# Chunked linear attention with experts: two heads in one contraction, state products on 64x64 tiles, rounds written out

## What was changed

In `pv` two heads of a chunk are put on top of each other in the contraction: the scores of one lie in rows 0 to 63, those of the other in rows 64 to 127, and each matmul is 128 rows by 32 columns instead of 64 by 32, half as many of them. The values must then lie at both heights, with zeros for the other head: four transfers per sequence copy them from `v` to `vx`. `kv` and `inter` go to 64x64 tiles, four heads each, again half as many matmuls; the state has 64 columns instead of 32, masked to each head's own block. The scores go to other halves of the array's columns. The sums of squares take four matmuls of 32 columns where there was one of 128. Loads of x use four semaphores, those of the first sequences are issued earlier and those of the later ones inside the rounds. Two small operations of each layer norm go from GpSimd to ScalarE, the two evacuations of the values become one, those of both tiles' queries and keys are joined, and some tiles reuse the space of `wmod`. PSUM banks are assigned anew. The one loop becomes a list of calls for the first rounds, a loop for rounds 2 to 12, in another order on every engine and with the expert stages a round later, and a list of calls for the rest. The columns of the weights of the values and the rows of Wo are permuted on the host to fit.

```diff
-        v = two("v", [P, NT, H // 2, 3 * D])
-        kT = two("kT", [P, NT, NH, P])
+        v = two("v", [P, NT, E])
+        vx = two("vx", [P, NT, 2, 2, P])
+        kT = two("kT", [P, NT, NH, 2, C])
         q_m = two("q_m", [P, NT, NH, 2, 2, C])
         qdT = two("qdT", [P, NT, NH, 2, C])
-        kvm = sb("kvm", [P, 3, NH, 2 * D])
-        state = two("state", [P, 3, NH, 2 * D])
-        pT = two("pT", [P, NR, NH, 2, C])
-        sqr = two("sqr", [P, NH, NT * P])
+        kvm = sb("kvm", [P, 3, NH, C])
+        state = two("state", [P, 3, NH, C])
+        pT = two("pT", [P, 2, 2, NH, 2, C])
...
+            load(2)
+            load(3)
             sp.dma_start(wmod[:, :, 2 * E:], wmod_dram[:, :, 2 * E:]).then_inc(S["wmod2_loaded"], 16)
-            load(2)
+            load(4)
...
+            def spread_values(b):
+
+                if not on(b):
+                    return
+                sp.wait_ge(S["v_done"], b + 1)
+                if b >= 2:
+                    sp.wait_ge(S["pv_ps"], 2 * (b - 1))
+                else:
+                    sp.wait_ge(S["const_done"], 5)
+                for f in range(2):
+                    for j in range(2):
+                        m = j ^ f
+                        sp.dma_start(vx[b % 2][C * j:C * j + C, :, f, m], v[b % 2][C * f:C * f + C, :, m * P:(m + 1) * P]).then_inc(
+                            S[f"vx_loaded{b % 2}"], 16)
...
+            for i in range(2, 13):
+                spread_values(i)
+                load(i + 8)
+                store(i - 8)
+                experts_gate(i - 6)
+                attention_gate(i - 1)
...
-                for c in (0, 1, 2):
-                    f = slice(C * (c % 2), C * (c % 2) + C)
+                for cs in ((0, 1), (2,)):
                     for n in range(NH):
-                        for r in range(NR):
-                            h = 8 * n + 2 * r
-                            lhsT = kd[b % 2][f, c // 2, h:h + 2, :].rearrange("p h d -> p (h d)")
-                            at = (c // 2 * NH + n) * 2 * D
-                            last = mm(kv_ps[c % 2][32 * r:32 * r + 32, at:at + 2 * D], lhsT, heads(b, c, n, r))
+                        for x in range(2):
+                            for c in cs:
+                                t, f = c // 2, c % 2
+                                h = 8 * n + 4 * x
+                                at = (t * NH + n) * C
+                                lhsT = kd[b % 2][C * f:C * f + C, t, h:h + 4, :].rearrange("p h d -> p (h d)")
+                                rhs = v[b % 2][C * f:C * f + C, t].rearrange("p (m d n r x) -> p n r x m d", m=2, n=NH, r=2, x=2)
+                                last = mm(kv_ps[f][C * x:C * x + C, at:at + C], lhsT, rhs[:, n, x])
                 last.then_inc(S["kv_ps"], 1)
...
                                 at = (t * NH + n) * 2 * C
-                                last = mm(scores_ps[C * f:C * f + C, r, at:at + 2 * C],
-                                          kT[b % 2][rows, t, n, C * f:C * f + C],
+                                last = mm(scores_ps[C * j:C * j + C, 2 * f + r // 2, at:at + 2 * C], kT[b % 2][rows, t, n, f],
                                           q_m[b % 2][rows, t, n, f].rearrange("p x q -> p (x q)"))
                 last.then_inc(S["sc_ps"], 1)
 
...
                 for c in (1, 2, 3):
                     t, f = c // 2, c % 2
                     for n in range(NH):
-                        for r in range(NR):
-                            rows = slice(32 * r, 32 * r + 32)
-                            last = add(o_strip(f, rows, t, n), state[b % 2][rows, c - 1, n, :], qdT[b % 2][rows, t, n, f, :],
-                                       c < 3 and n == 0, False)
+                        for x in range(2):
+                            rows = slice(C * x, C * x + C)
+                            at = C * strip(n, x)
+                            last = add(o_ps[at:at + C, n, c * C:c * C + C], state[b % 2][rows, c - 1, n, :],
+                                       qdT[b % 2][rows, t, n, f, :], c == 1, False)
                 last.then_inc(S["inter_ps"], 1)
...
             def pv(b, t):
                 if not on(b):
                     return
                 pe.wait_ge(S["pT_done"], 2 * b + t + 1)
-                pe.wait_ge(S["v_done"], b + 1)
+                pe.wait_ge(S[f"vx_loaded{b % 2}"], 64 * (b // 2 + 1))
                 for n in range(NH):
-                    for x in range(2):
-                        for f in range(2):
-                            for r in range(NR):
-                                rows = slice(C * f, C * f + C)
-                                last = add(o_strip(f, slice(32 * r, 32 * r + 32), t, n),
-                                           v[b % 2][rows, t, 4 * n + r, D * x:D * x + 2 * D],
-                                           pT[t][rows, r, n, x, :], False, x == 1)
+                    for f in range(2):
+                        c = 2 * t + f
+                        for r in range(2):
+                            for x in range(2):
+                                at = C * strip(n, r) + 32 * x
+                                lhsT = vx[b % 2][:, t, f].rearrange("p m (d s) -> p s (m d)", d=D)[:, 4 * n + 2 * r + x]
+                                last = add(o_ps[at:at + 32, n, c * C:c * C + C], lhsT, pT[t][:, f, r, n, x, :], False, True)
                 last.then_inc(S["pv_ps"], 1)
...
                 pe.wait_ge(S["ssum_done"], b + 1)
                 for t in range(NT):
-                    last = mm(bank("SS")[:, t:t + 1], sqr[b % 2][:, 0, t * P:(t + 1) * P], ones[:])
+                    for r in range(NR):
+                        c = t * P + 32 * r
+                        last = mm(bank("SS")[32 * r:32 * r + 32, t:t + 1], sqr[b % 2][:, 0, c:c + 32], ones[:])
                 last.then_inc(S["ss_ps"], 1)
...
+            for i in range(2, 13):
+                project(i + 1, 0)
+                t5(i - 7)
+                t4(i - 5)
                 out_proj(i - 2)
                 project(i + 1, 1)
+                scores(i)
+                base(i - 7)
+                t1(i + 3)
+                f1(i - 5)
                 lora_b(i - 7)
-                scores(i)
+                values(i + 1)
+                t2(i + 1)
                 inter(i)
-                f1(i - 5)
-                project(i + 1, 0)
+                kv(i + 1)
...
+            def moments(b, mv, neg, ve, x):
+
+                p = b % 2
+                act.wait_ge(S[f"mean{x}"], b + 1)
+                if b >= 2:
+                    act.wait_ge(S[f"nmr{x}_done"], b - 1)
+                elif b == 0:
+                    act.wait_ge(S["const_done"], 5)
+                act.activation(ve[p][:], mv[p][:, :, 1], ACT.Identity, bias=eps[:, 0:1])
+                act.activation(neg[p][:], mv[p][:, :, 0], ACT.Copy, scale=-1.0).then_inc(S[f"ve{x}_done"], 1)
...
+                act.activation(v[b % 2][:].rearrange("p t c -> p (t c)"), bank("V"), ACT.Copy).then_inc(S["v_done"], 1)
...
-                odd = kv_ps[1][:, 0:NH * 2 * D].rearrange("p (n e) -> p n e", n=NH)
-                own = pair[:].unsqueeze(1).broadcast_to([P, NH, 2 * D])
-                dve.tensor_tensor(s[:, 0], even[:, 0], own, ALU.mult)
-                dve.tensor_tensor(kvm[:, 1], odd, own, ALU.mult).then_inc(S["kvm_done"], 1)
-                dve.tensor_tensor(kvm[:, 2], even[:, 1], own, ALU.mult).then_inc(S["kvm_done"], 1)
+                even = kv_ps[0][:, 0:2 * NH * C].rearrange("p (c n e) -> p c n e", c=2, n=NH)
+                odd = kv_ps[1][:, 0:NH * C].rearrange("p (n e) -> p n e", n=NH)
+                same = own[:].unsqueeze(1).broadcast_to([P, NH, C])
+                dve.tensor_tensor(s[:, 0], even[:, 0], same, ALU.mult)
+                dve.tensor_tensor(kvm[:, 1], odd, same, ALU.mult).then_inc(S["kvm_done"], 1)
+                dve.tensor_tensor(kvm[:, 2], even[:, 1], same, ALU.mult).then_inc(S["kvm_done"], 1)
```

More of the change, by code:

```diff
@@ L167, in build, with beside, strip @@
         scores_ps = ps[:, SC:SC + NR, :]
[L168 to L179, removed]
+        def beside(use):
+            return ps[:, BANK[use]:BANK[use] + 2, :]
+        o_ps = beside("O0")[:, :, 0:NT * P]
+        def strip(n, half):
+            return half if n == 0 else 1 - half
         kv_ps = [bank(f"KV{f}") for f in range(2)]
@@ L227, in _ @@
             sp.dma_start(wb[:], a["wb"]).then_inc(S["w2_loaded"], 16)
-            for b in range(3, NB):
+            for b in range(6, 8):
                 load(b)
@@ L251, in store, with store_gates @@
                 sp.dma_start(out_dram[b], X[:, b]).then_inc(S["stored"], 16)
[L253 to L259, removed]
+            def spread_values(b):
+                if not on(b):
+                    return
+                sp.wait_ge(S["v_done"], b + 1)
[8 more added lines that the diff above has]
+                            S[f"vx_loaded{b % 2}"], 16)
+            def store_gates():
```

(532 more changed lines are left out.)

287 lines of the change are left out of this document (131 added, 156 removed), and 6 rows, old and new, of tables (FREED, S).

## The program it belongs to

```python
def step(kv, qkv):                                    # one chunk of positions, per head
    qi, ki, vi = qkv
    inter = einsum('bhcd,bhde->bhce', qi * q_decay, kv)
    scores = einsum('bhcd,bhsd->bhcs', qi, ki) * dmask
    intra = einsum('bhcs,bhse->bhce', scores, vi)
    kv_new = r_C * kv + einsum('bhcd,bhce->bhde', ki * k_decay, vi)
    return kv_new, inter + intra
...
h = layernorm(x) * (1 + ca) + sa
x = x + ga * (rms_norm(attention(rotary(h @ Wq), rotary(h @ Wk), h @ Wv)) @ Wo)
h = layernorm(x) * (1 + cb) + sb
out = x + gb * (h @ weight.T + experts(h))            # top 2 of 8, rank 16
```

## Where the time went without the edit

| | us | |
|---|---|---|
| time, median of three | 291.43 | 290.87 to 291.45 |
| the profiled execution's own time | 291.31 | span in the trace 289.5 |
| TensorE busy | 266.0 | 92% of the span |
| VectorE busy | 221.9 | 77% |
| GpSimd busy | 198.6 | 69% |
| ScalarE busy | 165.7 | 57% |

### One profiled run, no edit

How to read it: one execution, slowest core, us unless ns; L and a number is a source line. 1 busy time by engine, 2 the same in 40 slices (tenths; PEclk the granted TensorE clock), 3 DMA queues, 4 the chain that set the end, 5 groups by cost and what they waited for, 6 DMA issues and landing times.

```text
span 289.5 us, 14554 instructions
## 1 busy us (share of the span) xinstructions
PE 266.0 (92%) x5992; PEld 233.8 (81%) x5992; DVE 221.9 (77%) x659; ACT 165.7 (57%) x402; POOL 198.6 (69%) x314
## 2 busy tenths in 40 slices
PE   1499889999999999999999999999999998997873
PEld 1487668897888889898998989898999887896763
DVE  2656978868677796878878796879696978799991
ACT  2546375573777766756665849484655454545620
POOL 4645847647767877767777788576676757689743
PEclk9999999999999999999999999999999999999999
DMA  7966320000000010001111111111020111202132
GB/s 222 361 210 182 117 80 5 20 5 24 8 16 17 25 31 17 29 12 44 37 38 41 38 43 38 38 42 39 5 67 12 51 28 45 74 20 91 64 103 72
DMA packets 17041, 17.45 MB, mean 60 GB/s; under 512 B 2624, under 2 KB 16064, under 8 KB 16976
## 3 DMA queue, kind: packets, MB, share of 16 engines
q1 hardware_dynamic: 15536, 16.32, 17.8%
q10 hardware_dynamic: 1440, 0.21, 0.4%
HBM read 12.29 MB, written 4.23 MB: 57 GB/s over the span
## 4 chain that ended last, share of the span: by engine, by line
PE 69%; DVE 9%; issue 8%; POOL 6%; ACT 3%; DMA 2%; POOLq 1%; SPq 0%; DVEq 0%; ACTq 0%
PE ps L265 42%; PE ps L268 19%; PE ps L357 4%; PE ps L320 2%; DMA X<-in_x 2%; PE ps L472 2%; DVE state L965 1%; POOL h2Tlo L788 1%; POOL X L817 1%; ACT h2T L564 1%; POOL rstd L736 1%; PE ps L439 1%; DVE z L1066 1%; DVE pT L983 1%; POOL nmr L738 1%
## 5 line engine op out<-in xcount | busy, mean ns | idle before, releaser
L265 PE MATMUL ps<-wqkv_hi,hThi 128*128 128x512 f32 (+1 forms) x128 | 47.4, 370 | 0.0
L265 PE MATMUL ps<-wqkv_lo,hThi 128*128 128x512 f32 (+1 forms) x128 | 44.2, 345 | 0.0
L265 PE MATMUL ps<-wqkv_hi,hTlo 128*128 128x512 f32 (+1 forms) x128 | 44.1, 344 | 0.0
L983 DVE TENSOR_TENSOR pT<-ps,dmask 128x1024 f32<-128x1024 f32 x32 | 37.6, 1216 | 2.2 <-PE ps L265 2.2
L767 POOL TENSOR_TENSOR kd<-qk,kdecay 64x256 f32<-64x256 f32 (+1 forms) x32 | 19.8, 620 | 19.5 <-issue 16.1
L654 ACT ACTIVATE sqr<-ps 128x512 f32<-128x512 f32 x16 | 9.6, 598 | 40.1 <-PE ps L268 40.1
L614 ACT ACTIVATE qk<-ps 128x256 f32<-128x256 f32 x32 | 12.4, 387 | 33.0 <-DVE rots L932 33.0
L754 POOL TENSOR_TENSOR qk<-rotc,rots 128x256 f32<-128x256 f32 x32 | 23.4, 733 | 9.5 <-DVE rots L932 9.5
L733 POOL TENSOR_SCALAR neg<-mv 128x2 f32<-128x2 f32 x32 | 8.3, 258 | 30.0 <-DVE mv L897 29.4
L268 PEld LDWEIGHTS ps<-pT,v 64*32 64x32 f32 x2048 | 22.2, 105 | 8.0 <-issue 7.2
L810 POOL TENSOR_TENSOR X<-X,up 128x512 f32<-128x512 f32 x16 | 20.4, 1273 | 11.8 <-DVE up L1016 11.8
(11 more groups left out here) (109 smaller groups left out, 812.9 us busy)
## 6 DMA issues: line engine op xcount, KB each, us to landing
X<-in_x SPq DMA_DIRECT2D x16, 256.0 KB, 3.6
out<-X SPq DMA_DIRECT2D x16, 256.0 KB, 2.2
gate_a<-gates_dram SPq DMA_DIRECT2D x16, 128.0 KB, 2.9
gate_b<-gates_dram SPq DMA_DIRECT2D x16, 128.0 KB, 3.0
wmod<-in_wmod SPq DMA_DIRECT2D x1, 1024.0 KB, 9.8
wqkv<-in_wqkv SPq DMA_DIRECT2D x1, 768.0 KB, 7.4
wmod<-in_wmod SPq DMA_DIRECT2D x1, 512.0 KB, 4.1
dmask<-in_dmask SPq DMA_DIRECT2D x1, 512.0 KB, 10.6
```

The source lines that it names most:

```text
L265: return pe.matmul(out, lhsT, rhs, start=start, stop=stop)
L983: dve.tensor_tensor(pT[t][:].rearrange("p r n x q -> p r (n x q)"), scores_ps[:, :, t * NH * 2 * C:(t + 1) * NH * 2 * C], dmask[:], ALU.mu ...
```

## Expected

TensorE was taken as the limit in the middle of the run, with idle holes at both ends. The terms summed as 291.4 - 23 - 5 + 2 = 265 us, 8 times in 10 between 255 and 275.

## Timing with the edit

New time over old: 0.9859, so faster.

The changed kernel takes 288.42 us, the median of four runs (285.15 to 290.65), against 291.44 us: a ratio of 0.9859 with a 95% interval of 0.9811 to 0.9907. The ratio leaves out the run of 290.65, which fell in a slower state. By the medians the kernel gained 3.0 us where 26 were forecast; that is clear of the noise but under 2%, nearer to no change than to the faster kernel forecast, and the time lies above the range. The profiled execution took 287.81 us, its span is 285.9.

What follows compares the result with a forecast made beforehand.

Steps and rivals of the forecast that it cites:

- Half the records, half the time: TensorE's three small products each round: pace per record kept, time halved, saving 1.45 us a round, 23 us in sixteen rounds.
- counted as nothing: Sums of squares, 0.50 us a round: four narrow products for each wide one, no gain or loss entered.
- In-order queues will lose a little: Full rounds: VectorE needs about 12.5 us of a 14.1 us round; queues that full lose 2 us to each other.
- the rival: Gate-product experiment: VectorE's whole load or something else sets the round; round within 0.15 of 15.94, time 286-290 us; no chance given.
- The ends: 5 us back, forecast from the idle slices: Both ends of the run: written-out ends and earlier loads of x take back about 5 of TensorE's 23.5 us idle.
- The direction: Whole kernel: faster, with a chance of 0.93, against 0.03 for no change and 0.04 for slower.
- the strongest way to a slower time: Value copies wait in one queue; product with values stands 2 us every round, about 297 us; slower had chance 0.04.

## Looking back

### Why the prediction was wrong

**The main cause, in one place.** The change was forecast to bring 291 us to 265 and brought it to 288.4. Two things took the gain, and each was shown by taking it away. The new layout of the values makes TensorE read elements 32 bytes apart; with adjacent reads (columns of other heads in the sums, the same matmuls) the kernel took 283.3 us. And the new order with the new banks closes a loop between TensorE and VectorE in every full round; with the experts' gate product put before the selection, the only edit, it took 281.25 us. Both together gave 274.1 us: 14.3 of the 23 us missed. The rest is matmuls that cost more than forecast even with adjacent reads, and the end of the run, where nothing was gained.

**Half the records, half the time: wrong for two of three products.** The prediction took the pace per record as kept and summed 1.45 us saved a round. From one start to the next, queries times state did fall from 0.80 to 0.40 us. The product with the values fell from 1.44 to 1.17 instead of 0.75. Keys times values rose from 0.55 to 1.05 instead of falling to about 0.3. The times before end with the start of the next instruction on TensorE's timeline:

```profile
153.56 1.19 PE L265 MATMUL ps<-war,h2T 128*128 128x136 f32 x8
...
157.50 0.65 PE L472 MATMUL ps<-ident,xm 128*128 128x128 f32 x4
...
161.87 0.63 PE L320 MATMUL ps<-ident,xn 128*128 128x128 f32 x4
...
163.42 0.39 PE L265 MATMUL ps<-wo_hi,aThi 128*128 128x256 f32 x1
```

With the sums of squares (0.37 to 0.15, counted as nothing) the four save 0.39 us, not 1.45. In keys times values 0.48 of the 1.05 us is the spacing, since the adjacent read took 0.57; that is still no less than the 0.55 before, so half the records with twice the columns saved nothing there. In the product with the values spacing is 0.16, and the rest is left when it is gone: with adjacent reads 64 records of 128 rows by 32 columns take 1.01 us, 15.8 ns each, where 128 of 64 by 32 took 1.44 us, 11.2 ns each. The larger tile does twice the contraction in 1.4 times the time, so the saving is there, but not half. Which part of the larger tile costs this was not separated.

The Trainium skill, "SBUF — State Buffer", in the section on DMA port swizzle, says that SBUF is read in lines of 16 bytes and that each access to a new line pays a penalty, so that float32 can be strided for free only up to that line. The trace agrees in direction: at 32 bytes the mean weight load of the product with the values was 151 ns and with adjacent elements 110, the mean matmul of keys times values 293 and 220 ns.

**"In-order queues will lose a little": the step that failed most.** The prediction gave 2 us for it, in the belief that TensorE stays the limit. In a full round of the changed kernel TensorE does less work than before and yet the round grew from 15.54 to 15.94 us. The loop is: transposes, queries times state and keys times values end; VectorE takes the state, goes through its list to the masks, the selection and the gate product of the experts; that product frees PSUM bank 1, which the next transposes need; TensorE has nothing else in its order and stands for 0.8 us, in six rounds of the profiled execution. No engine is full in such a loop: TensorE was busy 38.42 of 40 us, VectorE 34.84. With the gate product ahead of the selection the wait was gone and the round 14.94 us, so the rival, that VectorE's load itself was too large, falls. The term put at 2 us was worth about 7 (288.42 against 281.25). Keys times values lies in this loop as well, so its dear reads were paid there too: with adjacent reads alone the round was 15.28 us, still with the wait.

**A stall that moved onto the path.** The selection of the experts is 16 elements a row, and took 0.17 us when GpSimd was between long operations, but 1.81 us in the changed kernel, where it starts inside one long GpSimd operation and ends with the next (164.17 and 164.13 us; with adjacent reads alone 161.60 and 161.56). In the kernel before the operation on the state had the same fate, with 1.44 us for two instead of about 0.5, but there TensorE did not wait for VectorE in that stretch. Here it stood in front of the gate product.

The Trainium skill, "SBUF — State Buffer", in the section on SBUF's two separate sides, says that a VectorE operation with two SBUF inputs and a GpSimd operation that reads SBUF exclude each other for whole instructions. The long selection fits that, as both its inputs lie in SBUF; VectorE's product of 0.42 us at 164.82, with two SBUF inputs as well, ran unhindered beside GpSimd's power operation of 164.45 to 165.16, so the trace does not show it for every GpSimd operation.

**The ends: 5 us back, forecast from the idle slices, came out the other way.** Early rounds, where no experts run yet, did gain: 11.18 us from 65.51 - 54.33, against 12.36 before, more than the four products account for; which part of the new order gave the rest was not separated. At the transposes of the last sequence the changed kernel was 10.8 us ahead. But the new order had put work behind that point: the experts' base products (normalised input times the weight) run a round later, so those of eight sequences were still to come there, and of seven before, and the last sequence but one still had its products with the state and the values ahead, which the kernel before had done by then. The experts' low-rank products are eight in both. TensorE's timeline, the transposes of the last sequence, before and after, and the windows view from there to the end (the granted clock of TensorE is the third number from the end):

```profile
238.81 0.60 PE L357 MATMUL ps<-ident,qk 128*128 128x128 f32 x4
...
238.81:289.50 50.69, 40.09 (x560) 35.51 (x558) 40.13 (x109) 22.27 (x53) 34.16 (x47) 1.00 0.21 67
```

```profile
228.00 1.04 PE L425 MATMUL ps<-ident,qk 128*128 128x128 f32 x8
...
228.00:286.00 58.00, 44.31 (x590) 40.98 (x588) 44.13 (x119) 26.35 (x65) 35.57 (x42) 0.92 0.25 66
```

The last stretch took 57.9 us instead of 50.7, with TensorE busy 44.3 instead of 40.1 us and idle 13.6 instead of 10.6. Part of the busy time is the clock. It was 1.00 before; here it fell to the lower of its two levels, 1.2 GHz, twice while TensorE still had work, after it had stood for 1.45 us before 248.00 and for 2.37 us before 276.72. The windows view shows the first of these times:

```profile
249.50:252.50 3.00, 3.00 (x15) 3.00 (x14) 2.20 (x8) 0.18 (x1) 1.27 (x1) 0.50 0.00 0
```

What that costs can be read from two runs whose program is the same from this point on. The same stretch with adjacent reads alone, then with both edits:

```profile
224.45:281.60 57.15, 43.43 (x590) 40.01 (x588) 43.92 (x119) 26.34 (x65) 35.48 (x42) 0.92 0.24 67
```

```profile
216.74:271.40 54.66, 40.76 (x590) 37.12 (x588) 44.05 (x119) 26.34 (x65) 35.42 (x42) 0.98 0.24 70
```

At the higher clock TensorE was busy 2.7 us less and the stretch was 2.5 us shorter. So of the 7.2 us lost at the end some 2.7 are the clock, 1.5 more work, and 3.0 more idle time (an estimate from these windows). The clock changes from one execution to the next: the changed kernel took 285.15 us with a mean clock of 0.995, and 287.81 and 289.03 with 0.984. The two main causes do not rest on it: with 0.983 or 0.984 too, adjacent reads alone took 283.5 us, the gate product first 281.75, and both 274.9. A kernel with the experts a round earlier was not tried, so how much of the end it would give back stays open.

**What held.** The direction was right, by little. The copies of the values by transfer, named as the strongest way to a slower time, cost nothing that shows: they landed 2.5 us after issue (median), with most of a round to spare, and in the full rounds of the changed kernel shown here the product with the values started without a wait.

### What to carry to other kernels

Halving the number of small matmuls does not by itself halve their time. Here it did for queries times state; with operands spaced out, and with twice the rows or columns to a matmul, it did not. Before counting on it, look at how the new layout is read by TensorE, and price it by a product that has both the shape and the spacing. When the limiting engine is given less to do in a fixed order, follow the PSUM banks round the circle: the longest way from an engine back to itself, through the others' in-order lists, is the next limit, and it can be longer than the old round though no engine is full. A lead in the middle of a pipeline counts only after subtracting the work that was put off to its end, and what a fall of TensorE's clock there costs, 2.5 us here.

### What the runs showed of the hardware that was not expected

A moving operand of 64 columns with elements 32 bytes apart took keys times values from 0.57 to 1.05 us for 24 records. Weights spaced like that cost less: 64 records went from 1.01 to 1.17 us. A VectorE operation on 16 elements a row lasted 1.81 us without any wait in the record and ended with GpSimd's long operation; next to short ones it took 0.17. And four column tiles of 128 rows follow each other at 15.8 ns a record, where eight tiles of 64 rows went at 11.2 ns. At the end of the run a granted clock of 0.92 instead of 0.98 went with a stretch of 57.15 instead of 54.66 us in the same part of the program.
